# A fused attention and expert kernel: a new head with Ln/Exp roots, a first table layer on ScalarE, and no filler matmuls before the first row maximum

## The chip, the cores and the metric

The kernel runs on the 8 cores of one Trainium2 chip, one program on all of them, each on 4 of the 32 images. The metric is the device time of the slowest core in microseconds (us); lower is better. In a core, TensorE (PE) multiplies, VectorE (DVE), ScalarE (ACT) and GpSimd (POOL) work elementwise, and SyncE (SP) issues transfers. The engines run apart from one another and meet at semaphores.

## What is computed

For each of 32 images with 375 tokens of 64 features:

```python
scores = x @ score_proj                      # one score per token
top_idx = top_k(scores, 187)                 # the better half, in order
h = x[top_idx] * sigmoid(scores[top_idx])
n = layernorm(h)
q, k, v = split(n @ qkv_w.T + qkv_b)         # 8 heads of 8
attn = (q / |q|) @ (k / |k|).T * exp(min(logit_scale, log 100))
rel  = sign(d) * log1p(|d|)                  # d: distance of two tokens
bias = relu(rel @ mlp1_w.T + mlp1_b) @ mlp2_w.T + mlp2_b
h = h + (softmax(attn + bias) @ v) @ proj_w.T + proj_b
xn = layernorm(layernorm(h)) * gamma + beta
y  = sum over the 2 chosen of 8 experts: w_e * (gelu(xn @ W1[e] + b1[e]) @ W2[e] + b2[e])
out = h + y
```

## The kernel before

Each core takes its 4 images in one pass whose order is written out by hand for each engine. The 187 kept tokens of an image stand in two tiles of 94 partitions. Every engine runs its own list in order; an instruction that waits holds all that stand behind it on that engine.

**The head** (to the first row maximum). POOL builds an identity `ident` and the table `before`, fills `V` with zeros (L328) and multiplies tokens by the score weights (`prod`, L334). DVE sums them to scores (`sum_score`, L623). PE lays the scores of one image out in a row (`scores_row`, L1048), DVE compares each token with the row to get its rank (`rank_column`, L630) and writes a one-hot matrix (`place_column`, L636), and PE multiplies by that to gather the kept tokens in order (`gather`, L1060). ACT copies them out (`gathered_tokens`, L405, and an Exp for the sigmoid, L408). DVE gates them (`gate_step`, L645 on), takes mean and variance (`moments`) and their root (`ln_step`), and normalises (`normalise`, L691). PE transposes (L1071), ACT copies (L413), PE multiplies by the q, k, v weights (L1082), ACT squares and copies (L420, L421), DVE sums squares and takes roots (`len_step`, L700 on) and scales the heads (`scale_heads`, L722). Images 0 and 1 are groups of one image each, images 2 and 3 form the third group.

**Roots.** Each root is 11 instructions (`rsqrt`): a shift and a subtraction on the bits, then three Newton rounds of three:

```python
elif n % 3 == 2:
    scalar_tensor_tensor(t, y, -0.5, y, mult, mult)
elif n % 3 == 0:
    tensor_tensor(t, t, v, mult)
else:
    scalar_tensor_tensor(y, t, 1.5, y, add, mult)
```

**The bias table.** PE multiplies the log distances by the first layer (L1252), ACT applies Relu (L398), PE the second layer (L1261), ACT writes `dist` and `dist16` (L519), DVE splits them into two f16 parts (L909, L913). SP stores the rows to DRAM (L289) and reads them back shifted, one row per partition, as `bias_q` (L291) and `bias_k` (L293). The first row maximum needs `bias_q`, the first logits `bias_k`.

**Attention.** The scaled heads are split in three f16 parts (ACT L426 and L433, POOL L351) and transposed (PE `transpose_heads`, L1096; ACT L439, DVE `transposed_keys`, L735). `row_max` (PE L1113, L1115) makes the logits once for their row maximum (DVE `split_max`, L742, 8 per image); `queries_less_max` (PE L1124, ACT L444) turns them again with the maximum in; `logits` (PE L1140, L1143) makes the transposed logits, 8 per image, and ACT takes Exp (L451). `weigh` (L1158) and what follows make the attention output. The images overlap: while image b is in `logits`, image b+1 is in `row_max`. The experts come last (L1207, L1230).

**Fillers.** `keep_awake(n)` (L1241) issues n matmuls of 128x128 whose result nobody reads. There are 7 in f32 at the start, 30, 10, 12, 26 and 10 in f16 between the first gathers and the first row maximum, and 4 behind each `row_max` of image 0 with 8 more at the end.

## Time and profile before

| | us |
|---|---|
| median of 3 runs | 117.04 (116.85 to 117.09) |
| the profiled execution | 115.78 |
| its span on the page's core, core 7 | 114.0 |
| spans of the eight cores | 112.4 to 114.0 |
| PE, DVE, ACT, POOL busy | 98.0, 90.9, 50.0, 30.5 |

The span runs from a core's first instruction to its last; 1.8 us of the profiled execution lie outside it. All times below are from the span's start. A row of the timeline gives start, duration, engine, line, operation, result and operands, how many instructions were merged (x), and in brackets how long the engine had stood idle and what ended that.

### The profile page before, as it was taken

To read this page: it belongs to the slowest core of one execution; us is meant where nothing else is said; L and a number is where in the kernel's file an instruction comes from. 1 tells how busy PE (TensorE), PEld (TensorE's weight loads), DVE (VectorE), ACT (ScalarE), POOL (GpSimd) and SP (SyncE) were. 2 spreads that over 40 slices of the span, in tenths; PEclk is the share of its full clock that TensorE was granted. 3 is DMA by queue.
4 is the path that set the end of the run, shared out by engine and by line. 5 is a ranking of instruction groups with operands and counts; after the bars stand their busy time and mean duration, and the time that the engine had idled before them with its cause. 6 is when DMAs were issued, how large, how long until landed. Compare 5 with 4: busy or idle time off the path is not lost. (4 is left out here: it accounts for less than half of the span.)

```text
span 114.0 us, 2521 instructions; the slowest of 8 cores (112.4 to 114.0 us)
## 1 busy us (share of the span) xinstructions
PE 98.0 (86%) x871; PEld 71.4 (63%) x871; DVE 90.9 (80%) x371; ACT 50.0 (44%) x133; POOL 30.5 (27%) x63
## 2 busy tenths in 40 slices
PE   2919999999686979788899899998999999999950
PEld 2814554899584656554378346864785688888840
DVE  4727958995979999667973875798979989999992
ACT  4101132312167316843179216542778956537230
POOL 7983090000040000400013950000000006668720
PEclk9999999999999999999999999999999999999995
...
DMA packets 8220, 2.63 MB, mean 23 GB/s; under 512 B 5531, under 2 KB 8196, under 8 KB 8208
## 3 DMA queue, kind: packets, MB, share of 16 engines
...
q10 hardware_dynamic: 1110, 0.01, 0.6%
q8 instruction: 7, 0.11, 0.4%
...
HBM read 2.27 MB, written 0.21 MB: 22 GB/s over the span
## 5 line engine op out<-in xcount | busy, mean ns | idle before, releaser
L742 DVE TENSOR_REDUCE stack<-s 94x2 f16<-94x374 f32 x32 | 17.0, 546 | 3.5 <-PE s L1115 3.2
L451 ACT ACTIVATE P<-s 94x376 f32<-94x376 f32 (+1 forms) x32 | 15.1, 476 | 6.9 <-PE s L1143 6.8
L377 POOL TENSOR_TENSOR yw<-yw 94x256 f32<-94x256 f32 (+2 forms) x18 | 9.1, 504 | 30.8 <-DVE yw L853 29.9
L1140 PE MATMUL s<-bias_k,flip 96*94 96x376 f16 (+1 forms) x64 | 15.9, 329 | 1.5 <-ACT qT L444 0.7
L1241 PE MATMUL s<-ident 128*128 128x128 f16 (+1 forms) x142 | 14.3, 261 | 2.3 <-POOL ident L320 2.3
L1241 PEld LDWEIGHTS s<-ident 128*128 128x128 f16 (+1 forms) x142 | 12.8, 132 | 3.2 <-POOL ident L320 2.3
L351 POOL TENSOR_TENSOR stack<-qn,stack 94x128 f16<-94x128 f32 x8 | 3.2, 424 | 41.9 <-ACT stack L426 41.9
L1113 PE MATMUL s<-bias_q,flip 96*94 96x374 f16 x32 | 11.0, 342 | 3.0 <-DVE stack L742 1.8
L498 ACT ACTIVATE hT<-s,b1c 128x188 f32<-128x188 f32 x32 | 11.2, 418 | 3.1 <-PE s L1207 2.9
L1143 PE MATMUL s<-qT,kT 128*94 128x188 f16 (+1 forms) x64 | 10.4, 243 | 0.0
L1115 PE MATMUL s<-kT,qT 128*94 128x374 f16 x32 | 10.3, 323 | 0.0
L1230 PE MATMUL s<-w,hT 128*94 128x64 f32 x96 | 10.0, 249 | 0.0
L1230 PEld LDWEIGHTS s<-w,hT 128*94 128x94 f32 x96 | 8.8, 162 | 1.4 <-issue 1.1
L1143 PEld LDWEIGHTS s<-qT,kT 128*94 128x94 f16 (+1 forms) x64 | 7.8, 122 | 2.5
L1140 PEld LDWEIGHTS s<-bias_k,flip 96*94 96x94 f16 (+1 forms) x64 | 6.2, 122 | 4.5 <-ACT qT L444 1.5
L1113 PEld LDWEIGHTS s<-bias_q,flip 96*94 96x94 f16 x32 | 3.8, 120 | 7.5 <-DVE stack L742 4.7
L735 DVE COPY kT<-s 32x376 f16<-32x376 f16 x16 | 5.6, 349 | 3.6 <-ACT qT L439 3.2
L1060 PEld LDWEIGHTS MA<-X,onehot 125*94 125x94 f32 x48 | 6.1, 221 | 2.8 <-issue 2.3
L1158 PE MATMUL MB<-P,V 93*32 93x188 f32 (+1 forms) x128 | 7.8, 332 | 0.0
L1207 PE MATMUL s<-xsT,w1s 128*128 128x188 f16 x64 | 7.8, 245 | 0.0
L444 ACT ACTIVATE qT<-s 128x376 f16<-128x376 f16 x4 | 1.9, 483 | 11.6 <-PE s L1124 11.6
L1060 PE MATMUL MA<-X,onehot 125*94 125x65 f32 x48 | 6.7, 310 | 0.3 <-DVE onehot L636 0.3
...
## 6 DMA issues: line engine op xcount, KB each, us to landing
...
bias_q<-dist_rows_dram SPq DMA_DIRECT2D x1, 421.5 KB, 7.3
...
```

The source lines that it names most:

```text
L377: nc.gpsimd.tensor_tensor(yw[:, m, 0:half, :], yw[:, m, 0:half, :], yw[:, m, half:2 * half, :], ALU.add).then_inc(y_sum, 1)
L451: nc.scalar.activation(P[0:rows, pair, 2 * k:2 * k + 2, :].rearrange("p j l -> p (j l)"), s2[0:rows, 512 * k:512 * k + 2 * LQ], ACT.Exp, s ...
L498: nc.scalar.activation(hT[:, e, 2 * b:2 * b + 2, :].rearrange("p t l -> p (t l)"), layer1[n % 4][:, 0:LQ], ACT.Gelu, bias=b1c[:, e:e + 1], ...
L742: nc.vector.tensor_reduce(stack[:, b, half, 0, 2 * j:2 * j + 2, 24:25], s1[0:HALF, 512 * (n % 2):512 * (n % 2) + 2 * NSEL].rearrange("p (h ...
L1060: last = mm(MA[0:HALF, at:at + C + 1], onehot[:, b, c, half * HALF:(half + 1) * HALF], X[:, b, c, :], start=c == 0, stop=c == TC - 1)
L1113: mm(o.rearrange("p (h m) -> p h m", h=2), flip16[:, STEP, :], bias_q[:, 2 * j:2 * j + 2, shear:shear + NSEL], start=True, stop=False)
L1115: mm(o.rearrange("p (h m) -> p h m", h=2), qT1[:, b, g, half * HALF:(half + 1) * HALF], kT[:, b, g, hh:hh + 2, 0:NSEL], start=False, stop= ...
L1140: mm(s2[0:rows, at:at + 2 * LQ].rearrange("p (h l) -> p h l", h=2), flip16[:, r, 0:rows], bias_k[:, h0:h0 + 2, shear + r:shear + r + LQ], ...
L1143: last = mm(s2[0:rows, at + j * LQ:at + (j + 1) * LQ], kT[:, b, g, 2 * k + j, tile * HALF:tile * HALF + rows], qT2[:, g, :], start=False, ...
L1158: last = mm(MB[QW * hh:QW * hh + QW, g * LQ:(g + 1) * LQ], V[0:rows, b, tile, 4 * g + hh, :], P[0:rows, u, hh, :], start=tile == 0, stop=t ...
L1230: last = mm(o[:, (e - at) * C:(e - at + 1) * C], hT[:, e, m, :], w2[:, e, :], start=False, stop=True, skip_group_check=True)
L1241: mm(s2[:, 1536:1664], operand[:, :], operand[:, :], start=True, stop=True)
```

## The change

- **Root.** The Newton rounds for the roots of the three token groups, of the lengths and of the experts' first chunk go from three to one. Their starting value is now ScalarE's: an Ln and an Exp with scale -0.5 (`token_root`, `length_root`, `norm_root`). Ln and Exp lie in one function table, loaded by hand at the start. The length root is folded with the head scale (6 steps for 14), the token root has 4 steps for 12. Experts' chunks 1 and 2 keep the old root.
- **Bias table.** The first layer is one ScalarE Relu with a scale and a bias per partition, over a row of distances read into 96 partitions. The second layer is one product, read twice, forwards and backwards, out of PSUM.
- **Weights.** The host turns the q, k, v, output and expert weights; their four transposes and three copies in the kernel go, and fewer transfers bring them.
- **Scores.** X of images 0 and 1 is the first transfer on SP, and DVE makes the products of these two itself. The zeros of `kT` come from ScalarE and not from POOL.
- **Order.** The PE, DVE and ACT lists of the head are rewritten. The 88 fillers between the first gather and the first row maximum go; those at the very start are 10 for 7, and those beside `row_max` stay.

The diff, cut to its core:

```diff
-NORMED = 1 + RSQRT
-LENGTHS = 3 + RSQRT
+NORMED = 4
+LENGTHS = 6
+NEWTON = 3
+LENBIG = 2.0 ** 40
+EXP_LN = "natural_log_exp_and_others"
...
 def _(sp):
+    for b in range(2):
+        sp.dma_start(X[:, b, :, 0:C], x_v[b, :, :, :]).then_inc(x_loaded[b], 16)
     sp.dma_start(flip16[:, :, :], shifts).then_inc(flip_loaded, 16)
-    sp.dma_start(wscore[:, :], score_proj.rearrange("f o -> o f").broadcast_to([TP, C])).then_inc(c_wscore, 16)
-    for b in range(B):
+    for b in range(2, B):
         sp.dma_start(X[:, b, :, 0:C], x_v[b, :, :, :]).then_inc(x_loaded[b], 16)
-    for half in range(2):
-        sp.dma_start(w_raw[:, half, :], qkv_w[half * META:(half + 1) * META, :]).then_inc(c_qkvw, 16)
...
+    sp.dma_start(w_qkv[:, :], w_qkv_t).then_inc(c_qkvw, 16)
...
-    sp.dma_start(wp_raw[:, :], proj_w).then_inc(c_projw, 16)
...
     nc.gpsimd.memset(V[0:HALF, :, :, :, D:D + 1].rearrange("p b t h o -> p (b t) (h o)"), 1.0).then_inc(const_pool, 1)
-    nc.gpsimd.memset(kT[:, :, :, :, :].bitcast(f32), 0.0).then_inc(const_pool, 1)
...
 def _(act):
-    act.dma_start(rel[:, :], rel_log).then_inc(c_rel, 16)
-    act.dma_start(m1t[:, :], mlp1_w.rearrange("m c -> c m"), allow_slow_non_contiguous=True).then_inc(c_m1t, 16)
+    act.dma_start(wscore[:, :], score_proj.rearrange("f o -> o f").broadcast_to([TP, C])).then_inc(c_wscore, 16)
+    act.dma_start(m1[:, :], mlp1).then_inc(c_m1, 16)
+    act.dma_start(rel[:, :], rel_log.rearrange("(o n) -> o n", o=1).broadcast_to([META, REL])).then_inc(c_rel, 16)
+    nc.scalar.preload_act_table_set(EXP_LN)
     act.wait_ge(const_pool, 5)
     nc.scalar.activation(ident16[:, :], ident[:, :], ACT.Copy).then_inc(const_act, 1)
-    act.dma_start(m1b[:, :], mlp1_b.rearrange("(m o) -> m o", o=1)).then_inc(c_m1b, 16)
-    act.dma_start(m2t[:, :], mlp2_w.rearrange("h m -> m h"), allow_slow_non_contiguous=True).then_inc(c_m2, 16)
+    act.dma_start(m2t[:, :], mlp2_t).then_inc(c_m2, 16)
...
-
-    act.wait_ge(c_m1b, 16)
-    for r in range(2):
-        act.wait_ge(const_pe, r + 1)
-        nc.scalar.activation(hid[:, r * REL:(r + 1) * REL], s2[0:META, 512 * r:512 * r + REL], ACT.Relu,
-                             bias=m1b[:, :]).then_inc(const_act, 1)
+    zeroed = kT[:, :, :, :, :].rearrange("p b g h l -> p (b g h l)").bitcast(f32)
+    nc.scalar.activation(zeroed, ident[:, 0:1].broadcast_to(list(zeroed.shape)), ACT.Copy,
+                         scale=0.0).then_inc(keys_zeroed, 1)
+
+
+    act.wait_ge(c_rel, 16)
+    act.wait_ge(m1_bias, 1)
+    nc.scalar.activation(hid[:, :], rel[:, :], ACT.Relu, bias=m1b[:, :], scale=m1[:, 1:2]).then_inc(const_act, 1)
+
...
         b0, count = GROUPS[g]
...
+    def token_root(g):
+
+        t = slice(2 * GROUPS[g][0], 2 * GROUPS[g][0] + kept(g))
+        act.wait_ge(ln_steps, NORMED * g + 1)
+        nc.scalar.activation(ln_l[:, t], ln_v[:, t], ACT.Ln).then_inc(ln_root, 1)
+        act.wait_ge(ln_root, 2 * g + 1)
+        nc.scalar.activation(ln_y[:, t], ln_l[:, t], ACT.Exp, scale=-0.5).then_inc(ln_root, 1)
+
...
+    act.wait_ge(const_dve, 2)
+    act.wait_ge(const_pe, 1)
+    nc.scalar.activation(dist[:, :], MB[0:H, 0:REL], ACT.Identity, bias=m2bs[:, :],
+                         scale=KSCALE).then_inc(const_act, 1)
+    nc.scalar.activation(dist16[:, 2, 1:1 + REL], reversed_dist, ACT.Identity, bias=m2bs[:, :],
+                         scale=KSCALE).then_inc(const_act, 1)
     gathered_tokens(0)
-
-    act.wait_ge(const_dve, 2)
-    for r in range(2):
-        act.wait_ge(const_pe, 3 + r)
-        nc.scalar.activation(dist[:, :] if r == 0 else dist16[:, 2, 1:1 + REL],
-                             s2[0:H, 1024 + 512 * r:1024 + 512 * r + REL], ACT.Identity,
-                             bias=m2bs[:, :], scale=KSCALE).then_inc(const_act, 1)
+    token_root(0)
     gathered_tokens(1)
-
-    act.wait_ge(const_pe, 8)
-    nc.scalar.activation(w_qkv[0:C, 0:2 * META], MB[0:C, 0:2 * META], ACT.Copy).then_inc(const_act, 1)
-    nc.scalar.activation(w_proj[0:C, :], MB[0:C, 192:192 + C], ACT.Copy).then_inc(const_act, 1)
-    nc.scalar.activation(b1c[:, :], MB[:, 256:256 + E], ACT.Copy).then_inc(const_act, 1)
     normed_tokens(0)
+    token_root(1)
     queries_keys_values(0)
     act.wait_ge(const_dve, 5)
     nc.scalar.activation(qk_scale[:, 0, :], ls[:, :], ACT.Exp).then_inc(const_act, 1)
+    length_root(0)
     act.wait_ge(const_pool, PADS)
     high_parts(0)
...
+    dve.wait_ge(c_m1, 16)
+    nc.vector.scalar_tensor_tensor(m1b[:, :], m1[:, 0:1], 0.0, m1[:, 2:3], ALU.mult, ALU.add).then_inc(m1_bias, 1)
+
+    dve.wait_ge(c_wscore, 16)
+    for b in range(2):
+        dve.wait_ge(x_loaded[b], 16)
+        nc.vector.tensor_tensor(prod[:, b, :, :], X[:, b, :, 0:C],
+                                wscore[:, :].rearrange("p (o f) -> p o f", o=1).broadcast_to([TP, TC, C]),
+                                ALU.mult).then_inc(own_products, 1)
+        sum_score(b)
     for c in range(TC):
         rank_column(0, c)
     for c in range(TC):
...
         rank_column(1, c)
     for c in range(TC):
         place_column(1, c)
-    sum_score(2)
-    sum_score(3)
+
+    dve.wait_ge(const_act, 3)
+    nc.vector.tensor_copy(dist16[:, 0, 1:1 + REL], dist[:, :]).then_inc(const_dve, 1)
     for i in range(3):
         gate_step(0, i)
     moments(0)
-    for n in range(NORMED):
+    ln_step(0, 0)
+    sum_score(2)
+    sum_score(3)
+    for n in range(1, NORMED):
         ln_step(0, n)
-        if n % 3 == 1 and n < 3 * TC:
-            rank_column(2, n // 3)
     normalise(0)
-
-    dve.wait_ge(const_act, 4)
-    nc.vector.tensor_copy(dist16[:, 0, 1:1 + REL], dist[:, :]).then_inc(const_dve, 1)
+    rank_column(2, 0)
+    rank_column(2, 1)
     for i in range(3):
         gate_step(1, i)
+    rank_column(2, 2)
     dve.wait_ge(const_dve, 3)
     nc.vector.tensor_tensor(dist16[:, 1, 1:1 + REL], dist[:, :], dist16[:, 0, 1:1 + REL], ALU.subtract).then_inc(const_dve, 1)
     moments(1)
     dve.wait_ge(c_ls, 16)
     nc.vector.tensor_scalar(ls[:, :], ls[:, :], LOG100, None, ALU.min).then_inc(const_dve, 1)
-    for n in range(5):
+    ln_step(1, 0)
+    for c in range(TC):
+        place_column(2, c)
+    len_step(0, 0)
+    len_step(0, 1)
+    for n in range(1, NORMED):
         ln_step(1, n)
-        if n < TC:
-            place_column(2, n)
-    for n in range(LENGTHS):
+    for n in range(2, LENGTHS):
         len_step(0, n)
-        if n + 5 < NORMED:
-            ln_step(1, n + 5)
     scale_heads(0)
     normalise(1)
     for c in range(TC):
...
         if n == 2:
             add_attention(1)
             norm_moments(0)
-        if n >= 4:
-            for i in range(3 * (n - 4), 3 * (n - 3)):
-                norm_step(0, i)
+        if n == 3:
+            norm_step(0, 0)
+    for i in range(NEWTON):
+        norm_step(0, 1 + i)
     norm_tokens(0)
     norm_parts(0)
...
             mm(s2[:, 1536:1664], operand[:, :], operand[:, :], start=True, stop=True)
     pe.wait_ge(const_pool, 5)
-    keep_awake(7, ident)
+    keep_awake(10, ident)
     pe.wait_ge(const_pool, 8)
     pe.wait_ge(const_dve, 1)
     scores_row(0)
-    pe.wait_ge(c_rel, 16)
-    pe.wait_ge(c_m1t, 16)
-    for r in range(2):
-        mm(s2[0:META, 512 * r:512 * r + REL], m1t[:, :], rel[:, r * REL:(r + 1) * REL], start=True,
-           stop=True).then_inc(const_pe, 1)
-        if r == 0:
-            scores_row(1)
+    pe.wait_ge(c_m2, 32)
+    pe.wait_ge(const_act, 2)
+    mm(MB[0:H, 0:REL], m2t[:, :], hid[:, :], start=True, stop=True).then_inc(const_pe, 1)
+    scores_row(1)
     gather(0)
-
-    pe.wait_ge(c_m2, 32)
-    for r in range(2):
-        pe.wait_ge(const_act, r + 2)
-        mm(s2[0:H, 1024 + 512 * r:1024 + 512 * r + REL], m2t[:, :], hid[:, r * REL:(r + 1) * REL],
-           start=True, stop=True).then_inc(const_pe, 1)
-        if r == 0:
-            scores_row(2)
+    scores_row(2)
     gather(1)
-    pe.wait_ge(c_qkvw, 32)
-    pe.wait_ge(c_projw, 32)
-    for r in range(2):
-        nc.tensor.transpose(MB[0:C, r * META:(r + 1) * META], w_raw[:, r, :], ident[0:META, 0:META]).then_inc(const_pe, 1)
...
-
-    pe.wait_ge(const_act, 5)
-    keep_awake(30)
-    pe.wait_ge(const_act, 8)
-    pe.wait_ge(c_qkvb, 16)
+    pe.wait_ge(c_qkvw, 16)
     transpose_tokens(0)
-    keep_awake(10)
     queries_keys_values(0)
-    keep_awake(12)
     gather(2)
+    pe.wait_ge(const_act, 4)
     scores_row(3)
-    keep_awake(26)
     transpose_tokens(1)
-    keep_awake(10)
     queries_keys_values(1)
     transpose_heads(0)
...
     pe.wait_ge(const_pool, PADS)
+    pe.wait_ge(keys_zeroed, 1)
...```

PE, from the first scores to the second gather (`s<-ident,X` is a scores row, `MA<-X,onehot` a gather). Before:

```order
L1241 MATMUL s<-ident 128x128 x7
L1048 MATMUL s<-ident,X 125x125 x3
L1252 MATMUL s<-rel,m1t 96x374
L1048 MATMUL s<-ident,X 125x125 x3
L1252 MATMUL s<-rel,m1t 96x374
L1060 MATMUL MA<-X,onehot 94x65 x6
L1261 MATMUL s<-hid,m2t 8x374
L1048 MATMUL s<-ident,X 125x125 x3
L1261 MATMUL s<-hid,m2t 8x374
L1060 MATMUL MA<-X,onehot 94x65 x6
```

Now, and on to the first row maximum (L1191, L1193):

```order
L1319 MATMUL s<-ident 128x128 x10
L1126 MATMUL s<-ident,X 125x125 x3
L1329 MATMUL MB<-hid,m2t 8x374
L1126 MATMUL s<-ident,X 125x125 x3
L1138 MATMUL MA<-X,onehot 94x65 x6
L1126 MATMUL s<-ident,X 125x125 x3
L1138 MATMUL MA<-X,onehot 94x65 x6
L1149 MATMUL s<-ident,xn 64x94 x2
L1160 MATMUL s<-w_qkv,xnT 94x192 x2
L1138 MATMUL MA<-X,onehot 94x65 x6
L1126 MATMUL MB<-ident,X 125x125 x3
L1149 MATMUL s<-ident,xn 64x94 x2
```

Three of the four table products are gone, the third scores row still stands ahead of the second gather, and no filler stands between the pieces.

DVE, from the moments of image 0 (BN_AGGR) to the gate of image 1 (`egate`). Before:

```order
L662 BN_AGGR mv<-stats 94x2 x2
L684 TENSOR_SCALAR ln_v<-mv 94x2
L669 TENSOR_SCALAR ln_i<-ln_v 94x2
L630 SCALAR_TENSOR_TENSOR flags,rank<-s,X,before 125x375
L671 TENSOR_SCALAR ln_y<-ln_i 94x2
L673 SCALAR_TENSOR_TENSOR ln_t<-ln_y 94x2
L675 TENSOR_TENSOR ln_t<-ln_t,ln_v 94x2
L630 SCALAR_TENSOR_TENSOR flags,rank<-s,X,before 125x375
```

Now:

```order
L702 BN_AGGR mv<-stats 94x2 x2
L735 TENSOR_SCALAR ln_v<-mv 94x2
L663 TENSOR_REDUCE X<-prod 125x3 x2
L724 SCALAR_TENSOR_TENSOR ln_t<-ln_y 94x2
L726 TENSOR_TENSOR ln_t<-ln_t,ln_v 94x2
L728 SCALAR_TENSOR_TENSOR ln_y<-ln_t,ln_y 94x2
L744 TENSOR_SCALAR xn<-hsel,mv,ln_y 94x64 x2
L670 SCALAR_TENSOR_TENSOR flags,rank<-s,X,before 125x375 x2
L685 TENSOR_SCALAR egate<-egate 94x2
```

The sums of images 2 and 3 moved behind the variance of image 0, where DVE waits for ScalarE's Ln and Exp; the ranks of image 2 moved behind the normalisation.

## Rows read from the trace of the kernel before

**Rows 1.** Busy us by stretch: PE, PEld, DVE, ACT, POOL, PEclk, DMA share, GB/s; core 7.
```profile
41.60:60.00 18.40, 15.70 (x130) 9.92 (x130) 14.78 (x65) 9.74 (x26) 1.70 (x6) 1.00 0.01 2
60.00:110.00 50.00, 47.98 (x493) 35.60 (x491) 42.34 (x176) 28.31 (x77) 16.16 (x34) 1.00 0.02 4
```
**Rows 2.** Timeline of PE, core 7.
```profile
2.27 3.35 PE L1241 MATMUL s<-ident 128*128 128x128 f32 x14 [2.27 <-POOL ident L320]
8.15 0.96 PE L1048 MATMUL s<-ident,X 125*125 125x125 f32 x3 [2.54 <-DVE X L623]
...
12.94 2.18 PE L1060 MATMUL MA<-X,onehot 125*94 125x65 f32 x12
...
21.54 3.38 PE L1241 MATMUL s<-ident 128*128 128x128 f16 x30
...
27.10 1.17 PE L1060 MATMUL MA<-X,onehot 125*94 125x65 f32 x12
...
28.48 1.62 PE L1241 MATMUL s<-ident 128*128 128x128 f16 x26
...
34.97 0.33 PE L1113 MATMUL s<-bias_q,flip 96*94 96x374 f16 x1 [0.22 <-DVE kT L735]
...
41.60 0.34 PE L1124 MATMUL s<-ident,stack 94*128 94x94 f16 x4
...
79.31 0.34 PE L1124 MATMUL s<-ident,stack 94*128 94x94 f16 x4 [0.45 <-DVE stack L742]
```
**Rows 3.** Timeline of PE, core 6.
```profile
20.25 3.30 PE L1241 MATMUL s<-ident 128*128 128x128 f16 x30
```
**Rows 4.** Core 6 by stretch: us, PE busy (x), PEclk, DMA share, GB/s.
```profile
22.00:23.00 1.00, 1.00 (x13) 0.50 0.00 0
23.00:24.00 1.00, 1.00 (x17) 0.83 0.07 16
```
**Rows 5.** Timeline of DVE, core 7.
```profile
9.15 0.61 DVE L630 SCALAR_TENSOR_TENSOR flags<-s,X,before 125x375 f16<-125x375 f32 x1 [0.63 <-PE s L1048]
...
10.75 0.77 DVE L636 TENSOR_SCALAR onehot<-place,rank 125x188 f32<-125x188 f32 x3
...
15.70 1.30 DVE L645 TENSOR_SCALAR egate<-egate 94x2 f32<-94x2 f32 x1 [1.25 <-ACT egate L408]
...
18.38 0.17 DVE L684 TENSOR_SCALAR ln_v<-mv 94x2 f32<-94x2 f32 x1
...
21.93 0.53 DVE L691 TENSOR_SCALAR xn<-hsel,mv,ln_y 94x64 f32<-94x64 f32 x2
...
27.05 0.42 DVE L700 TENSOR_REDUCE len_v<-sq 94x32 f32<-94x256 f32 x1 [1.40 <-ACT sq L420]
...
28.13 0.19 DVE L673 SCALAR_TENSOR_TENSOR len_t<-len_y 94x32 f32<-94x32 f32 x1
...
30.35 0.42 DVE L722 TENSOR_TENSOR qn<-qkv,qk_factor 94x256 f32<-94x256 f32 x1
...
39.82 1.72 DVE L742 TENSOR_REDUCE stack<-s 94x2 f16<-94x374 f32 x3 [0.16 <-PE s L1115]
```
**Rows 6.** Timeline of POOL in the head, core 7: its two large memsets.
```profile
5.29 1.80 POOL L328 MEMSET V<- 94x2048 f32 x1
...
14.23 2.75 POOL L345 MEMSET kT<- 128x3008 f32 x1
```
**Rows 7.** Timeline of SP: the store and the load of the bias rows.
```profile
23.79 0.28 SPq L289 DMA_DIRECT2D dist_rows_dram<-dist  x1
25.37 0.33 SPq L291 DMA_DIRECT2D bias_q<-dist_rows_dram  x1
```
**Rows 8.** The transfers by line: KB, and us from issue to landing.
```profile
bias_q<-dist_rows_dram SPq DMA_DIRECT2D x1, 421.5 KB, 7.1
```
**Rows 9.** Timeline of ACT, core 7.
```profile
27.28 0.20 ACT L531 ACTIVATE qk_scale<-ls 94x8 f32<-94x8 f32 x1
...
35.32 1.04 ACT L504 ACTIVATE w1raw<-w1raw 128x1024 f32<-128x1024 f32 x1
```

More of the change, by code:

```diff
@@ L71, in normed @@
 def normed(c):
-    return sum(4 * tiles(k) + 3 + RSQRT for k in range(c))
+    return sum(4 * tiles(k) + 3 + root(k) for k in range(c))
 def passed(eng, sem, value):
@@ L330, in _ @@
             pool.wait_ge(c_wscore, 16)
-            for b in range(B):
+            for b in range(2, B):
                 pool.wait_ge(x_loaded[b], 16)
@@ L543, in _ @@
             queries_less_max(0)
-            for u in range(3):
-                exps(0, u)
+            exps(0, 0)
+            token_root(2)
+            exps(0, 1)
+            exps(0, 2)
             high_parts(1)
@@ L580, in _ @@
                     normed_out(1)
+                if u == 6:
+                    norm_root(0)
             queries_less_max(3)
@@ L587, in _ @@
                     normed_out(2)
+            nc.scalar.preload_act_table(ACT.Gelu)
+            act.wait_ge(c_projw, 16)
             for b in range(B):
@@ L932, in _ @@
                 transposed_keys(0, hh)
-            for n in range(4):
-                len_step(1, n)
+            len_step(1, 0)
+            len_step(1, 1)
             for n in range(8):
@@ L940, in _ @@
             moments(2)
-            for n in range(NORMED):
+            ln_step(2, 0)
+            for n in range(2, LENGTHS):
+                len_step(1, n)
+            scale_heads(1)
+            for n in range(1, NORMED):
                 ln_step(2, n)
-                if n + 4 < LENGTHS:
-                    len_step(1, n + 4)
-                if n + 4 == LENGTHS - 1:
-                    scale_heads(1)
             normalise(2)
@@ L952, in _ @@
                 split_max(1, n)
-                if n >= 3:
-                    len_step(2, n - 3)
-            for n in range(5, LENGTHS):
+                if n in (5, 6):
+                    len_step(2, n - 5)
+            for n in range(2, LENGTHS):
                 len_step(2, n)
@@ L1007, in _ @@
             weight(0, 0)
-            for i in range(NORMED - 4):
+            for i in range(RSQRT - 3):
                 norm_step(2, 4 + i)
@@ L1015, in _ @@
             weight(0, 2)
-            for i in range(NORMED - 4, 10):
+            for i in range(RSQRT - 3, 10):
                 choose(1, i)
```

162 lines of the change are left out of this document (104 added, 58 removed).

## The prediction

> **What bounds the kernel now.** I read the busy times by stretch first. From 60 us on PE is busy 48.0 of 50.0 us, from 41.6 to 60 us 15.7 of 18.4 [rows 1]: behind the head PE is the bound, and it can only be reached earlier, not shortened by cheaper roots. So I went through the timelines of the head, up to PE's first `row_max` at 34.97 us and its first `queries_less_max` at 41.60 [rows 2]. There no engine is full; a chain runs through all of them: score, rank, gather, gate, root, transpose, product, root, heads, transpose. What shortens this chain moves the end. The reader should see four holds in it.
>
> First, PE waits at 8.15 for the score [rows 2], which stands behind POOL's fill of `V`, 5.29 to 7.09 [rows 6]. Second, the first gather starts at 12.94, though the last one-hot column was written by 11.52 [rows 2, 5]: table products stand ahead of it. Third, the gate of image 0 is a step on 94x2 values and takes 1.30 us; it ends at 17.00, just when POOL's fill of `kT` ends, 14.23 + 2.75 [rows 5, 6]. Fourth, the roots: variance to normalised tokens takes 18.38 to 22.46, squares to scaled heads 27.05 to 30.35 [rows 5].
>
> The clock is the fifth thing. On core 6 the granted clock is 0.50, its lower level of 1.2 GHz, while 30 fillers take 0.11 us each, and rises in the stretch from 23 to 24 us, 3 us after the fillers began [rows 3, 4]. On core 7 PEclk reads 1.00 throughout, but the durations say otherwise: 30 fillers at 21.54 take the same 0.11 us each, 26 at 28.48 take 0.06; a gather takes 2.18 us at 12.94 and 1.17 at 27.10 [rows 2]. PE runs the head at 1.2 GHz, and is at 2.4 GHz only behind the 30 fillers: 3 us after they began on core 6, under 5.5 us on core 7. I take 3 to 4.5 us as what the row maxima will run slow.
>
> **The sum, in times of core 7.**
>
> 1. *First scores row.* The new product and sum on DVE cost less than 0.42 + 0.42 us (a 94x256 product took 0.42 [rows 5]) and end near 6, if X lands by 5. PE however first does 10 fillers: 14 instructions took 3.35 us, so 20 take 4.8 and end at 7.05 [rows 2]. Scores row at 7.05 for 8.15: 1.1 us earlier.
> 2. *Gather 0.* Ranks begin 1.0 us behind the row's start (8.15 to 9.15) and columns end 2.4 us later [rows 2, 5]: 10.45. Now only one table product, ahead of scores row 1, stands near it, and both fit before 10.45. Gather at 10.45 for 12.94: 2.5 earlier.
> 3. *Gate 0.* `kT` is now filled by ACT: 128x3008 at the rate of 128x1024 in 1.04 us is 3.05 us [rows 9], from about 3.5 to 7, and the Relu behind it is done at 7.5, before PE asks. The hold of 1.15 us goes (1.30 less about 0.15, as the step on `ln_v` behind it takes 0.17). Gate ends at 17.00 - 2.5 - 1.15 = 13.35. The variance follows 1.4 us later (17.00 to 18.38), 14.75.
> 4. *Root 0.* In place of 11 steps: Ln and Exp on ACT, 0.20 each [rows 9] and 0.1 for each of three handovers, beside which the sums of images 2 and 3 (0.6) run; then 3 steps of 0.19 and 0.53 [rows 5]. 2.0 us: tokens at 16.75 for 22.46, 5.7 earlier.
> 5. *Gather 1, gate 1.* The gain does not hold for image 1. Scores row 2 stands ahead of gather 1 on PE and waits for the sum of image 2, at 15.3. Then 0.96 + 2.18: 18.45; ACT's copy and Exp, 0.6: gate 1 at 19.05. Behind it DVE does 1.4 us to the variance, plus one rank (0.6) and a table part (0.5): 21.6.
> 6. *Heads 0.* ACT's list has the root of image 1 ahead of the squares of image 0, so the squares wait for 21.6, then Ln and Exp: sum of squares on DVE at 22.6 for 27.05. From there 0.42 + 0.18, ACT's Ln and Exp 0.5 beside three Newton steps, four steps at 0.22: heads at 24.9 for 30.35, 5.4 earlier.
> 7. *First row maximum.* Heads to `row_max` took 4.6 us with a fast PE. Now PE is slow: about 3.1 us of its pieces lie here (transposes, q, k, v, heads, gather 3), and slow to fast is 2.18 to 1.17. That is up to 2.6 us more; part lies beside ACT and DVE, and I take 1.8. `row_max` at 31.3 for 34.97: 3.7 earlier. The bias rows don't hold it: the last table part leaves DVE near 20.9 for 23.7, store and load take 1.6 + 7.1 [rows 7, 8], landing 29.6.
> 8. *The eight row maxima* took 6.6 us. At 1.2 GHz one of them with its four fillers is 2 x 0.32 + 4 x 0.11 = 1.08 us on PE, against 0.57 on DVE [rows 5]. Slow for 3 to 4.5 us, as above, that is three to four maxima; the rest follow DVE at about 0.65, and 0.6 for DVE's last one. 7.3 us: `queries_less_max` at 38.6 for 41.60. **3.0 us earlier.**
> 9. *Behind it.* PE's wait of 0.45 us at 79.31 stands behind DVE's nine root steps between row maxima [rows 2]; those go, and `norm_root` lies on ACT where it would wait for PE. A like wait for image 1 is worth 0.2. `token_root(2)`, 0.4 us between ACT's first Exps, costs up to 0.2. Net 0.5 earlier. The length roots behind image 0 are hidden by ACT's order (the copies of the heads stand behind Exps) and count nothing; without that cover they would give 1 more.
>
> Sum: 3.5 us. The profiled execution of 115.78 would be 112.3. It lies 1.26 us under the median of the runs, 117.04; against that: **113.5 us**.
>
> **Bounds of what no row shows.** The two products on DVE run while POOL fills `V`. The nearest row is the gate step, which a POOL memset held to its end [rows 5, 6]. If it held the products as well, they would start at 7.09, the scores row at 7.9 instead of 7.05, and the sum would be 2.6 us, 114.4. I take no hold, since the gate is a step with one input in SBUF and a scalar, and a product has two. The Trainium skill, "SBUF — State Buffer", section "Who interferes with whom", says that a VectorE instruction with two SBUF inputs contends only with a GpSimd instruction that reads SBUF, and a fill reads nothing: by that rule there is no hold and 113.5 stands; no row here shows such a pair. X of image 0 costs something only if it lands later than 6.2; it is the first transfer now, and when it was the third, POOL did not wait for it at 7.09 [rows 6]. Step 7's 1.8 lies between 0.6 and 2.6, step 8's clock between nothing and all eight maxima slow (9.7 us).
>
> **The rivals.**
>
> *The head keeps nearly all it gains*, 17 in 100. If PE gets fast earlier, or its slow pieces lie beside others, `row_max` starts at 30.1, held by bias rows and keys, and the maxima take 6.6: 4.9 earlier there, 5.4 in all, 111.6 us. For it: PE was slow in the head before and cost little. Against: gather 3 now stands directly ahead of `row_max`.
>
> *The head gives back more*, 18 in 100: the hold on the products, a late X, or ACT's and DVE's lists waiting on each other (`token_root(1)` holds the squares). 1.0 to 1.5 us less: 114.4 to 115.
>
> *The clock stays low*, 8 in 100, on the other side. The 88 fillers were what brought it back, at 21.5 to 26 [rows 2]; now nothing like them lies between the gathers and `row_max`. Its price: all eight maxima slow end at 31.3 + 9.7 = 41.0, which leaves 0.6 of gain; and the 15.7 busy us of PE to 60 then stretch by about half a microsecond per microsecond of slow clock. With the 0.5 of step 9 that is 115.9 at 41 us, so it decides against the change when the clock stays low more than 2.3 us beyond: at 7 us beyond, 119.4. For it: 9 us of f32 work from 12 to 21.5 did not raise the clock. Against: the maxima with their fillers are f16 and back to back, like the 30 fillers that did.
>
> *The change moves only work beside the chain*, 2 in 100: 117. The four holds speak against it [rows 2, 5, 6]: each is followed at once by the chain's next step.
>
> **The numbers.** Forecast 55 in 100, with 112.6 to 114.4 of its own. The range takes in the larger gain and the smaller one, and stops short of the low clock: 111.3 to 115.5. A difference of 0.2% (0.23 us) is about what a measurement of this kernel can tell. Faster 0.91, the same 0.02, slower 0.07.
>
> **What would show it.** In the profile after: scores row at 7.0, gather 0 at 10.4, a gate step of 0.15 us, the first scaled heads near 25, gather 3 at 2.2 us, the first bias product of `row_max` near 31.3, its first three or four groups of fillers at 0.11 us each and the last at 0.06, `queries_less_max` near 38.6, and the same distance from there to the end less half a microsecond. I am wrong if the heads come later than 26.5, if the row maxima take over 8.5 us, or if the distance from 41.60 to the end grows.

## The result, and the profile after

| | before | changed | changed, timed again |
|---|---|---|---|
| median, us | 117.06 (beside the changed kernel) | 111.41 (110.82 to 112.74) | 111.98 |
| ratio to before, 95% interval | | 0.951 [0.942, 0.960] | 0.960 [0.954, 0.966] |
| profiled run: span of the slowest core | 114.0 | 109.1 | 110.6 |

Faster by 4.7 to 5.8 us by the ratios, where 3.5 were forecast. Profile against profile it is 115.78 to 110.82, 5.0 us. The ratios leave out executions in which one die was slowed (of x6 below, two of six are left, 122.01 and 123.69), the medians are over all.

Timeline of PE, core 5 (the slowest) of the changed kernel; it answers to [rows 2]:
```profile
2.27 4.27 PE L1319 MATMUL s<-ident 128*128 128x128 f32 x20 [2.27 <-POOL ident L326]
8.30 0.56 PE L1126 MATMUL s<-ident,X 125*125 125x125 f32 x3 [1.75 <-DVE X L663]
...
11.78 2.18 PE L1138 MATMUL MA<-X,onehot 125*94 125x65 f32 x12 [1.25 <-DVE onehot L676]
16.62 0.99 PE L1126 MATMUL s<-ident,X 125*125 125x125 f32 x3 [2.66 <-DVE X L663]
17.40 2.07 PE L1138 MATMUL MA<-X,onehot 125*94 125x65 f32 x12
...
28.92 2.15 PE L1138 MATMUL MA<-X,onehot 125*94 125x65 f32 x12
30.87 0.52 PE L1191 MATMUL s<-bias_q,flip 96*94 96x374 f16 x1
...
31.50 0.63 PE L1319 MATMUL s<-ident 128*128 128x128 f16 x4
...
33.47 0.39 PE L1319 MATMUL s<-ident 128*128 128x128 f16 x4
...
37.40 0.34 PE L1202 MATMUL s<-ident,stack 94*128 94x94 f16 x4
```
PE waits 1.75 us for the score, behind all 20 fillers. Then the forecast's picture is there: the gather at once behind its one-hot columns, gather 3 slow (2.15 us) right ahead of `row_max`, and the fillers of the maxima at 0.63 for four, later 0.39.

Timeline of DVE, the same core ([rows 5]):
```profile
7.41 0.36 DVE L956 TENSOR_TENSOR prod<-X,wscore 125x192 f32<-125x192 f32 x1 [1.73 <-DMA X<-in_x_dram]
...
14.54 0.22 DVE L685 TENSOR_SCALAR egate<-egate 94x2 f32<-94x2 f32 x1 [0.23 <-ACT egate L417]
...
16.14 0.17 DVE L735 TENSOR_SCALAR ln_v<-mv 94x2 f32<-94x2 f32 x1
...
17.39 0.53 DVE L744 TENSOR_SCALAR xn<-hsel,mv,ln_y 94x64 f32<-94x64 f32 x2
...
23.30 0.42 DVE L753 TENSOR_REDUCE len_v<-sq 94x32 f32<-94x256 f32 x1
...
25.15 0.42 DVE L784 TENSOR_TENSOR qn<-qkv,qk_factor 94x256 f32<-94x256 f32 x1
...
31.23 0.41 DVE L753 TENSOR_REDUCE len_v<-sq 94x32 f32<-94x256 f32 x1
31.68 0.18 DVE L758 TENSOR_SCALAR len_v<-len_v 94x32 f32<-94x32 f32 x1
31.89 0.55 DVE L804 TENSOR_REDUCE stack<-s 94x2 f16<-94x374 f32 x1
```
In the first row DVE waits 1.73 us for X of image 0; behind it in DVE's list, and still ahead of the ranks, stands the product of image 1, which matters under x0. The gate step is down from 1.30 to 0.22, from variance to normalised tokens it is 1.8 us for 4.1. The last three rows matter further down: DVE's first maximum is taken 1.0 us behind `row_max`'s first product.

Busy us by stretch of the same core (columns as in [rows 1]); the granted clock is the third number from the right:
```profile
22.00:31.00 9.00, 7.34 (x42) 6.68 (x43) 7.20 (x32) 3.88 (x14) 1.16 (x4) 0.50 0.57 93
...
32.00:33.00 1.00, 1.00 (x9) 0.73 (x8) 0.72 (x3) 0.97 (x3) 0.00 (x0) 0.50 0.55 135
33.00:34.00 1.00, 1.00 (x10) 0.75 (x9) 0.75 (x3) 0.97 (x3) 0.00 (x0) 0.84 0.16 35
34.00:35.00 1.00, 1.00 (x12) 0.68 (x9) 1.00 (x4) 1.00 (x3) 0.00 (x0) 1.00 0.03 10
```
The clock is at 1.2 GHz through the head and rises between 33 and 34 us: 0.84 in that stretch puts it at 33.3, 2.5 us behind the first `row_max`.

The four landmarks divide every run below. Times in us of the slowest core; in brackets the distance to the landmark before. The distance from the first product holds a wait that differs from core to core, see x0. The last column is the span's end.

| run | first product | first scaled heads (`qn`) | first `row_max` | `queries_less_max` 0 | end |
|---|---|---|---|---|---|
| before | | 30.35 | 34.97 (4.62) | 41.60 (6.63) | 114.0 (72.4) |
| changed | 7.41 | 25.15 (17.74) | 30.87 (5.72) | 37.40 (6.53) | 109.1 (71.7) |
| x0 changed, again | 8.16 | 26.14 (17.98) | 31.87 (5.73) | 38.93 (7.06) | 110.6 (71.7) |
| x1 fillers in the head's holes | 6.23 | 24.82 (18.59) | 30.54 (5.72) | 37.23 (6.69) | 108.9 (71.7) |
| x2 no fillers in the maxima | 8.20 | 26.24 (18.04) | 31.96 (5.72) | 38.88 (6.92) | 112.7 (73.8) |
| x4 gather 1 first | 6.84 | 23.49 (16.65) | 29.21 (5.72) | 36.10 (6.89) | 107.8 (71.7) |
| x5 `kT` on GpSimd | 7.81 | 28.60 (20.79) | 34.32 (5.72) | 40.82 (6.50) | 112.5 (71.7) |
| x6 roots on VectorE | 7.40 | 29.12 (21.72) | 34.84 (5.72) | 41.64 (6.80) | 122.4 (80.8) |
| y3 x6 with fillers behind the maxima | 7.92 | 29.33 (21.41) | 35.05 (5.72) | 42.55 (7.50) | 115.8 (73.3) |
| y2 X of image 0 alone | 7.04 | 26.89 (19.85) | 33.26 (6.37) | 40.50 (7.24) | 112.2 (71.7) |
| x3 before, without its 88 fillers | | 29.87 | 35.59 (5.72) | 42.51 (6.92) | 114.9 (72.4) |
| y1 before, `kT` on ScalarE | | 30.93 | 35.56 (4.63) | 42.18 (6.62) | 114.6 (72.4) |

### The profile page after: what moved, and what is told of

The parts are those of the page before. It is cut to its first block and busy times, and to the rows that moved or that the text cites. A ratio compares the mean times of both kernels' runs of the same rounds, so it can differ in the third digit from the quotient of the medians.

```text
span 109.1 us, 2290 instructions; the slowest of 8 cores (107.9 to 109.1 us)
## 1 busy us (share of the span) xinstructions
PE 90.6 (83%) x779; PEld 68.0 (62%) x779; DVE 83.8 (77%) x318; ACT 54.1 (50%) x144; POOL 27.0 (25%) x60
## 5 line engine op out<-in xcount | busy, mean ns | idle before, releaser
L804 DVE TENSOR_REDUCE stack<-s 94x2 f16<-94x374 f32 x32 | 16.9, 546 | 5.0 <-PE s L1193 4.5
L1191 PE MATMUL s<-bias_q,flip 96*94 96x374 f16 x32 | 11.4, 357 | 1.7 <-DVE stack L804 0.8
L1138 PE MATMUL MA<-X,onehot 125*94 125x65 f32 x48 | 8.6, 369 | 2.6 <-DVE onehot L676 2.6
L1138 PEld LDWEIGHTS MA<-X,onehot 125*94 125x94 f32 x48 | 8.1, 281 | 3.5 <-DVE onehot L676 3.5
L1319 PE MATMUL s<-ident 128*128 128x128 f16 (+1 forms) x60 | 8.3, 293 | 2.3 <-POOL ident L326 2.3
L1319 PEld LDWEIGHTS s<-ident 128*128 128x128 f16 (+1 forms) x60 | 7.4, 177 | 3.5 <-POOL ident L326 2.3
L1191 PEld LDWEIGHTS s<-bias_q,flip 96*94 96x94 f16 x32 | 4.1, 128 | 5.5 <-DVE stack L804 2.7
L1126 PE MATMUL s<-ident,X 125*125 125x125 f32 x9 | 2.5, 411 | 4.4 <-DVE X L663 4.4
## 6 DMA issues: line engine op xcount, KB each, us to landing
bias_q<-dist_rows_dram SPq DMA_DIRECT2D x1, 421.5 KB, 6.9
```

The source lines that it names most:

```text
L804: nc.vector.tensor_reduce(stack[:, b, half, 0, 2 * j:2 * j + 2, 24:25], s1[0:HALF, 512 * (n % 2):512 * (n % 2) + 2 * NSEL].rearrange("p (h ...
L1138: last = mm(MA[0:HALF, at:at + C + 1], onehot[:, b, c, half * HALF:(half + 1) * HALF], X[:, b, c, :], start=c == 0, stop=c == TC - 1)
L1191: mm(o.rearrange("p (h m) -> p h m", h=2), flip16[:, STEP, :], bias_q[:, 2 * j:2 * j + 2, shear:shear + NSEL], start=True, stop=False)
L1319: mm(s2[:, 1536:1664], operand[:, :], operand[:, :], start=True, stop=True)
```

## The experiments

All edits are to the changed kernel, unless said otherwise. My theory after the result: what the head gains reaches the end whole, but for what a slow PE takes between heads and `queries_less_max`, and that is less than I priced. The rivals: the clock had come back by other means, or one part (the roots, or the `kT` fill) carries it all.

**x0, the changed kernel again** (no edit).

> The changed kernel once more, as the yardstick for the variants beside it. Every theory expects the ratio to the kernel before near 0.951 (111.4 of 117.06 us), and behind queries_less_max the same distance to the end as in its first profile, 71.7 us on the slowest core.

Measured 111.98, ratio 0.960 [0.954, 0.966]. In the two profiled runs of this kernel the first product of the slowest core starts at 7.41 and 8.16, and on the sixteen cores anywhere from 5.42 to 8.24. From there to the heads it is 17.7 to 19.6 us. From the second product, that of image 1, it is 16.7 to 16.8 on fifteen of the sixteen cores and 16.95 on the last. The reason stands in DVE's list: product and sum of image 1 come ahead of the ranks of image 0. DVE, core 0 of x0, where this costs most:
```profile
5.46 0.36 DVE L956 TENSOR_TENSOR prod<-X,wscore 125x192 f32<-125x192 f32 x1 [0.51 <-DMA X<-in_x_dram]
...
8.23 0.36 DVE L956 TENSOR_TENSOR prod<-X,wscore 125x192 f32<-125x192 f32 x1 [2.03 <-DMA X<-in_x_dram]
...
8.90 0.60 DVE L670 SCALAR_TENSOR_TENSOR flags<-s,X,before 125x375 f16<-125x375 f32 x1
```
PE's scores row of image 0 started at 6.70 there, and its ranks begin 2.2 us later. So the head follows the landing of X of image 1. The ranks of image 0 ahead of the second product were not tried.

**x1, fillers in the holes of the head.**
```diff
             gather(0)
+            keep_awake(22)
             scores_row(2)
...
             transpose_tokens(0)
+            keep_awake(4)
             queries_keys_values(0)
+            keep_awake(12)
             gather(2)
```


> The changed kernel with 38 fillers put where PE idles in the new head: 22 behind gather 0, 4 and 12 around the first q, k, v product. Theory A (a low clock in this head lies mostly beside other engines, and costs the chain about 1 us between the heads and the first row maximum): if the fillers bring the clock back by gather 2, heads to first row maximum fall from 5.7 to about 4.7 us, and the whole kernel is 0.5 to 1.2 us faster than the changed one; if the clock does not come back, no change within 0.3 us. Theory B (the clock costs nothing here, and the gain over the forecast came from elsewhere): no change within 0.3 us even with the clock back.

Measured 111.63, ratio 0.956 [0.947, 0.964]: not to be told from x0. The product of the first `row_max` still takes 0.52 us; heads to `row_max` stay at 5.72 or 5.73 on all eight cores. On cores 1 and 6 the granted clock was 1.00 for a while in the head, from 15.8 to 22.6 and from 17.0 to 23.8 us, but 0.50 again ahead of the maxima; on the slowest core, 2, it was 0.50 from 13.0 to 33.4. On core 1 the heads come 15.6 us behind the second product, for 16.7: a slow PE costs something in the head too, there 1.2 us. So the 38 fillers did not keep the clock up to the maxima on any core, and this run decides neither theory for that stretch; x3 does.

**x2, no fillers between the maxima.**
```diff
                 row_max(0, n)
-                keep_awake(4)
-            keep_awake(8)
```


> The changed kernel without the 40 fillers beside the row maxima of image 0. Theory A: these are what brings the clock back at 32 to 34 us; without them PE reaches the logits at 1.2 GHz, the eight maxima still take about 6.5 us (0.64 us each on a slow PE against 0.6 on DVE), but the stage behind is slow for 3 us or more: 1 to 3 us slower than the changed kernel. Theory B: the clock comes back anyway with the maxima's own products and the time stays within 0.5 us.

Measured 114.09, ratio 0.979 [0.973, 0.985]: 2.1 us slower than x0. The maxima themselves take no longer (6.92), but the rest does, 73.8 for 71.7. Core 0 by stretch shows where the clock came back:
```profile
36.00:38.00 2.00, 0.71 (x5) 0.53 (x6) 1.91 (x14) 0.48 (x1) 0.00 (x0) 0.50 0.00 0
...
40.00:41.00 1.00, 1.00 (x6) 0.78 (x5) 0.93 (x5) 0.54 (x2) 0.00 (x0) 0.50 0.00 0
41.00:42.00 1.00, 1.00 (x8) 0.62 (x6) 0.37 (x2) 1.00 (x4) 0.29 (x1) 0.99 0.00 0
```
All eight maxima and the first logits ran at 1.2 GHz, and the clock was up only from 41 us. On six other cores it came up between 41.9 and 44.5. Core 7, the slowest, has a mean reading of 0.99, but its durations say otherwise: a pair of logit products takes 0.83 us until 45.4 and 0.48 behind it. With the 40 fillers the clock was up at 32.4 to 36.1 on all cores of both profiles, so they bring it back some 9 us sooner; that was the part of the filler work worth keeping.

**x3, the old head without its fillers** (an edit to the kernel before: all 88 between the second gather and the first row maximum go).
```diff
-            keep_awake(30)
             transpose_tokens(0)
-            keep_awake(10)
             queries_keys_values(0)
-            keep_awake(12)
...
-            keep_awake(26)
             transpose_tokens(1)
-            keep_awake(10)
```


> The kernel before without its 88 fillers between the first gather and the first row maximum, all else as it was. Theory A: its heads come as before (30.4 us) or up to 0.5 us earlier, since the 30 fillers of 3.4 us stand beside DVE's roots; the slow clock then costs about 1 us to the first row maximum and nothing in the maxima: 0.5 to 1.5 us slower than before, so about 118. Theory B (the fillers hold PE up as much as they help): within 0.3 us of before or faster. A third, the rival of the prediction: 3 us or more slower.

Measured 116.61 beside 116.91, ratio 0.999 [0.995, 1.003]. In the old head the fillers were worth nothing net, as theory B had it; theory A had 0.5 to 1.5 us of loss. Without them the heads come at 29.87, though this core's first score row was a microsecond later than in the profile of before (9.15 for 8.15), so 1.5 us earlier on an equal start; then 1.10 goes between heads and `row_max` (5.72 for 4.62, within 0.01 the same on all eight cores of either profile) and 0.3 in the maxima. The 1.5 us hold against the slowest cores of before, whose clock rose only behind the 30 fillers, at 25.0 to 26.0 us. On cores 1 and 6 it rose at 23.2 and 23.3, and their heads came at 28.77 with the fillers, as early as without (28.87 or 28.88 on four cores of x3). From heads to `row_max` this is the cleanest price of the slow clock: **1.1 us**, and I had taken 1.8.

**x4, gather 1 ahead of scores row 2**, and on DVE the gate steps of image 1 ahead of the ranks of image 2.
```diff
             gather(0)
-            scores_row(2)
             gather(1)
+            scores_row(2)
...
-            rank_column(2, 0)
-            rank_column(2, 1)
             for i in range(3):
                 gate_step(1, i)
+            rank_column(2, 0)
+            rank_column(2, 1)
             rank_column(2, 2)
```


> The changed kernel with gather 1 ahead of scores row 2 on PE, and the gate of image 1 ahead of the ranks of image 2 on DVE. Step 5 of the sum says that scores row 2 holds gather 1 by about 2.5 us (16.3 for 13.8) and the gate of image 1 by as much. If the chain runs through it: gate 1 near 17.9 in place of 20.1, the first heads 1 to 2 us earlier and the whole 0.5 to 2 us faster than the changed kernel. Rival: the ranks of image 2, now later by 0.5 to 1 us, and the bias rows' transfer (landing near 30.5) hold the first row maximum, and the gain is under 0.5 us.

Measured 110.32 beside 116.66, ratio 0.949 [0.942, 0.956], against x0's 0.960: about 1.1% under x0, though the two intervals touch. Against the first timing (0.951) the ratio alone tells nothing; the landmarks do: the heads come 15.6 to 15.8 us behind the second product on all eight cores, for 16.7 to 16.8, and everything behind them is as in x0. PE, core 7:
```profile
13.60 2.18 PE L1138 MATMUL MA<-X,onehot 125*94 125x65 f32 x12 [1.11 <-DVE onehot L676]
16.13 0.99 PE L1126 MATMUL s<-ident,X 125*125 125x125 f32 x3 [0.35 <-DVE X L663]
```
Gather 1 starts at 13.60 for 17.40, and scores row 2 loses nothing, since it waited 2.66 us for DVE anyway. This is the fastest version of the study.

**x5, the fill of `kT` back on POOL.**
```diff
+            nc.gpsimd.memset(kT[:, :, :, :, :].bitcast(f32), 0.0).then_inc(keys_zeroed, 1)
...
-            nc.scalar.activation(zeroed, ident[:, 0:1].broadcast_to(list(zeroed.shape)), ACT.Copy,
-                                 scale=0.0).then_inc(keys_zeroed, 1)
```


> The changed kernel with the zeros of kT filled by POOL again, behind its two small fills. Step 3 says that DVE's gate of image 0 is held until the fill ends: it would start at 14.5 and end near 17.4 in place of 14.8, 2.6 us later. Theory A: image 1's gate has about 1 us of slack behind it (DVE idles 1.08 us before it), so the heads come 1.3 to 2 us later and the whole is 1.2 to 2 us slower than the changed kernel. Rival (the hold is hidden by scores row 2 and gather 1): under 0.5 us.

Measured 114.50, ratio 0.981 [0.975, 0.989]: 2.5 us of the change's 4.7. DVE and POOL of core 2:
```profile
15.48 2.73 DVE L683 TENSOR_SCALAR egate<-egate 94x2 f32<-94x2 f32 x1 [0.23 <-ACT egate L415]
```
```profile
15.45 2.74 POOL L351 MEMSET kT<- 128x3008 f32 x1
```
The gate step starts with the fill and ends with it: 2.73 us for a step that takes 0.22 without. From the second product to the heads it is 19.2 us on most cores, for 16.7: the 2.5 us of the hold reach the heads whole, and the slack that the expectation saw ahead of image 1's gate covers nothing. Before, the step caught only the fill's last 1.3 us.

**y1, that part alone** (an edit to the kernel before: `kT` on ScalarE).
```diff
+            nc.scalar.activation(zeroed, ident[:, 0:1].broadcast_to(list(zeroed.shape)), ACT.Copy,
+                                 scale=0.0).then_inc(keys_zeroed, 1)
...
-            nc.gpsimd.memset(kT[:, :, :, :, :].bitcast(f32), 0.0).then_inc(const_pool, 1)
```


> The kernel before with one part of the change alone: the fill of kT is done by ScalarE early, not by GpSimd at 14.23 us. Theory (the parts are worth something by themselves, since the fill holds the gate step on 94x2 values): the gate step of image 0 goes from 1.30 to about 0.2 us and everything behind it on the chain comes 1.1 us earlier, first scaled heads near 29.2 for 30.35, time 0.9 to 1.1 us below the kernel before, ratio 0.991 to 0.992. Rival (each part shows only with the others, since the 30 fillers at 21.54 and the old order take up what comes earlier): the fillers end at 24.9 whenever the tokens come, heads stay at 30.3 and the ratio is within 0.998 to 1.002. Third possibility: ScalarE's fill delays the hidden layer of the distance table and with it the bias rows; then slower.

Measured 116.73, ratio 1.001 [0.997, 1.005]: nothing. DVE and PE of core 5 say where it goes:
```profile
15.70 0.17 DVE L648 TENSOR_SCALAR egate<-egate 94x2 f32<-94x2 f32 x1 [1.26 <-ACT egate L410]
...
20.81 0.53 DVE L694 TENSOR_SCALAR xn<-hsel,mv,ln_y 94x64 f32<-94x64 f32 x2
```
```profile
21.54 3.38 PE L1245 MATMUL s<-ident 128*128 128x128 f16 x30
24.71 0.52 PE L1075 MATMUL s<-ident,xn 94*64 94x94 f32 x2
```
The gate step is cured and the tokens come 1.1 us earlier, at 20.81 for 21.93 [rows 5]. PE however works off its list, table, gather 1, weight layouts, and then 30 fillers from 21.54, exactly as before [rows 2]; the transposes of tokens come behind them at 24.71, over three microseconds after the tokens. In the old head PE's list was the chain. The same edit is worth nothing there and 2.5 us in the new head. This edit and x3's together, in the old head, were not run.

**x6, the roots back on VectorE**, eleven steps each, in the new order and without any Ln or Exp for them:
```diff
-NORMED = 4
-LENGTHS = 6
+NORMED = 1 + RSQRT
+LENGTHS = 3 + RSQRT
...
-            token_root(0)
...
-                    newton(ln_v[:, t], ln_y[:, t], ln_t[:, t], ln_steps, NORMED * g, n)
+                    rsqrt(ln_v[:, t], ln_i[:, t], ln_y[:, t], ln_t[:, t], ln_steps, NORMED * g + 1, n - 1)
```


> The changed kernel with all roots as 11 steps on DVE again, in the new order of the rest. Step 4 and 6: variance to tokens grows from 1.8 to about 2.7 us for image 0, where 9 more steps stand in a row of 0.2 us each less what the sums hid; lengths take 2.0 us more, with the token root of image 1 (1.6 us more) in front of them, as the order here does not interleave the two. Theory A: heads 3.5 to 4.5 us later, and behind the head another 0.5 to 1.5 us: 4 to 6 us slower than the changed kernel, that is the better part of the change's gain. Rival: the Ln/Exp roots are worth under 2 us and the new order, the table and the fill carry the gain.

Measured 123.78, ratio 1.057 [1.046, 1.068]: slower than before the change, and by the ratios 11.3 us over x0, where 4 to 6 were expected. The head is 3.4 us longer (20.2 us from the second product for 16.8), and then the end lies 80.8 us behind `queries_less_max` for 71.7. Core 5 by stretch:
```profile
46.00:48.00 2.00, 1.11 (x9) 0.67 (x7) 1.84 (x9) 0.85 (x2) 0.00 (x0) 0.82 0.00 0
48.00:50.00 2.00, 2.00 (x9) 1.44 (x8) 1.25 (x4) 0.96 (x2) 0.00 (x0) 0.50 0.03 8
...
60.00:70.00 10.00, 10.00 (x68) 7.04 (x64) 4.29 (x17) 5.77 (x17) 1.60 (x6) 0.61 0.00 1
```
PE was at 2.4 GHz until about 47 us and had its holes there: waits of 0.67, 0.69 and 0.86 us at 41.3, 45.1 and 47.0. The clock fell to 1.2 GHz at 47.3 us and stayed there, with PE busy all the while, until 67.8. All eight cores read 0.50 from 50 to 60 us. In the other five executions of x6 the same program shows both courses side by side: five of the forty cores took 113.2 to 113.5 us at a mean granted clock of 0.88, nearly all others 119 to 122 us, most of them at 0.80 to 0.82. This is my rival with the low clock, at another place than I had put it.

**y3, x6 with 46 more fillers** at those holes. Some write to another place (`at`), so PE also waits a little earlier for the copies of the gathered tokens (`sel_out`):
```diff
-            keep_awake(8)
+            keep_awake(20)
...
             pe.wait_ge(k_loaded, 16 * 2)
+            pe.wait_ge(sel_out, 2 * len(GROUPS))
             for u in range(6):
                 logits(0, u)
+                if u == 4:
+                    keep_awake(10, at=MA[:, 0:128])
+            keep_awake(10, at=MA[:, 0:128])
             transpose_heads(1)
+            keep_awake(14, at=MA[:, 0:128])
             transpose_tokens(2)
```


> The roots stay on VectorE as in x6_roots_on_dve, and PE's holes behind the row maxima of image 0 (0.67, 0.70 and 0.86 us on core 5 between 41 and 48 us, just ahead of the fall of the granted clock to 0.50) are filled: 12 more fillers ahead of queries_less_max(0), 10 ahead of logits(0, 5), 10 ahead of transpose_heads(1) and 14 ahead of transpose_tokens(2), of 0.053 us each. Theory (the fall of the clock, not the roots themselves, costs 7 us behind the head): the granted clock stays at 1.00 behind 41 us on most cores, heads near 29, queries_less_max near 41.6, the distance to the end back from 80.8 to 72 to 74, time near 116 to 117, ratio 0.99 to 1.00. Rival (the roots on VectorE delay the stage behind the head by themselves, and the low clock is a companion): still over 121 us with the clock at 1.00. Third: the fillers do not keep the clock, 0.50 again from 48 us, and the time stays near 123.8.

Measured 117.38, ratio 1.006 [1.002, 1.010], by the ratios 6.0 us under x6. The clock holds, core 5:
```profile
46.00:48.00 2.00, 2.00 (x37) 1.92 (x35) 1.75 (x10) 0.92 (x4) 0.79 (x4) 1.00 0.06 12
48.00:50.00 2.00, 1.75 (x21) 1.30 (x18) 1.88 (x7) 1.57 (x4) 0.00 (x0) 1.00 0.00 0
```
The waits at 45.1 and 47.0 are gone; that of 0.67 us ahead of the first logits still stands, at 42.6, as it does in the changed kernel. So some 6 of x6's 11.3 us over x0 are the clock, and 5.3 are the roots themselves with these fillers. In the profiles of y3 and x0 it is 5.4: 3.4 in the head (21.41 for 17.98), 0.4 in the maxima (7.50 for 7.06) and 1.6 behind them (73.3 for 71.7), where DVE's root steps stand between maxima again.

**y2, X of image 0 alone on its way.**
```diff
                 sp.dma_start(X[:, b, :, 0:C], x_v[b, :, :, :]).then_inc(x_loaded[b], 16)
+                if b == 0:
+                    sp.wait_ge(x_loaded[0], 16)
```


> The changed kernel, but SyncE waits until the rows of image 0 have landed before it issues any other transfer. Theory (the first product on VectorE waits for a transfer that shares the 16 DMA engines with the ones issued behind it): the first product starts at 5.4 us on all cores, where it now starts between 5.4 and 8.2, and the heads follow it, near 23.5 on the slowest core if nothing else arrives late; ratio to the kernel before 1 us under the 0.960 of the repeated run, that is near 0.952. Rival (the spread comes from the start of the transfers themselves, or from the load of rel on ScalarE's queue): the first product keeps its spread up to 7.4 or 8.2, and the rest arrives later still, by about 2 us: the heads then wait for the rows of image 1 to 3 or for w_qkv, ratio 0.965 to 0.975.

Measured 113.46, ratio 0.973 [0.969, 0.977]: 1.5 us worse than x0. The first product still starts at 5.38 on core 0 and 7.04 and 7.42 on cores 7 and 3, so SyncE's later transfers do not hold it up, and the theory of the expectation missed. The second product now waits 2.7 us on core 7 (10.46), and by the order shown under x0 the ranks of image 0 wait with it: the heads still lie 16.4 to 16.7 us behind it on all cores. That is where the time goes. What spreads the landing by 2 us over the cores is open; ScalarE's queue, which loads `rel` at the same time, was not taken away.

## Why the prediction was off

The sign was right, the size was not: 3.5 us forecast, 4.7 to 5.8 measured, the first timing at the very edge of the range (111.4 at the median, 0.951 of 117.04 is 111.3). What failed is the price of the slow clock in steps 7 and 8. I charged 1.8 and 0.7 us for it; on the slowest core the two stretches came out 1.1 us longer and 0.1 us shorter than before. By its steps:

- **Step 1 missed.** The row was forecast at 7.05 "if X lands by 5"; X landed at 7.4 on the slowest core and the row came at 8.30. I had made it the bound that costs only beyond 6.2, and put it at no cost. The 20 fillers took 4.27 us, not 4.8, and held nothing. I also had the ranks follow the scores row alone; they stand behind the product and sum of image 1 as well, which on another core put them 2.2 us behind the row (x0), for the 1.0 that I took.
- **The V fill did not hold the product.** On core 2 the product at 5.44 ran beside POOL's fill and took 0.36 us; on core 5 at 7.41, with the fill over, 0.36 too. DVE and POOL of core 2:
```profile
5.44 0.36 DVE L956 TENSOR_TENSOR prod<-X,wscore 125x192 f32<-125x192 f32 x1 [0.49 <-DMA X<-in_x_dram]
```
```profile
5.29 1.80 POOL L334 MEMSET V<- 94x2048 f32 x1
```
The rule of the Trainium skill, "SBUF — State Buffer", "Who interferes with whom", agrees with this pair of rows, and the rival that hung on the hold is out. The 94x2 gate step with one tensor input was held to the fill's end, 2.73 us in x5.
- **Steps 2 to 4** are right in their distances. Row to gather is 3.48 (forecast 3.4), gate step to variance 1.4, variance to tokens 1.78 for 2.0. They come 1.2 to 1.4 us late, with X.
- **Steps 5 and 6** were priced too high: gather 1 to gate and on to the heads takes 7.75 us from 17.40 to 25.15, where I had 8.64 from 16.26. The last part, squares to heads, is 1.85 for 2.3. So the heads come at 25.15 for 24.9, and the late X is nearly made good.
- **Step 7 was mis-sized.** 5.72 us for the forecast 6.4: the slow PE costs 1.10 where I took 1.8. Nine of the profiled kernels have 5.72 or 5.73, x3 among them, the old head with a slow PE.
- **Step 8 was mis-sized**, and this is the largest miss: 6.53 (x0: 7.06) for the forecast 7.3. Part of it is chance. The clock came back 2.5 us behind the first `row_max` on this core, for the 3 to 4.5 that I took; over the sixteen cores of the two profiles it is 2.2 to 4.5, and the maxima take 6.42 us where it is shortest and 7.18 where it is longest, about 0.3 us for each microsecond (an estimate from these cores). At 3.8 and 3.9, the middle of what I took, they take 6.91 and 6.96, so at an equal clock I was some 0.35 too high. The reason is that I had read the 6.63 of before as the pace of eight maxima. It held a wait:
```profile
37.32 0.36 PE L1113 MATMUL s<-bias_q,flip 96*94 96x374 f16 x1 [0.92 <-DVE stack L742]
```
```profile
35.63 0.42 DVE L700 TENSOR_REDUCE len_v<-sq 94x32 f32<-94x256 f32 x1
36.08 0.18 DVE L705 TENSOR_SCALAR len_v<-len_v 94x32 f32<-94x32 f32 x1
36.29 0.18 DVE L669 TENSOR_SCALAR len_i<-len_v 94x32 int32<-94x32 int32 x1
36.51 0.18 DVE L671 TENSOR_SCALAR len_y<-len_i 94x32 int32<-94x32 int32 x1
```
These are PE and DVE of the kernel before, core 7. Root steps of image 1 stood ahead of DVE's first maximum (36.71, 1.74 us behind `row_max`'s product), and PE waited 0.92 for a free buffer. After the change two of those steps (0.4 us) are gone from that place, and `row_max` itself stands some 0.3 us later against DVE's copies of `kT`, behind the slow gather 3. DVE's first maximum is 1.02 behind, and the slow products fall into time that PE used to wait. That this covers the whole difference is argued from these rows; no run took the steps at 36 us away alone. I counted DVE's root steps at 79 us and overlooked the ones at 36.
- **Step 9** measured 0.7 for 0.5.

From the landmarks: 4.2 us at `queries_less_max` (forecast 3.0) and 0.7 behind it, 4.9 of span. The other 0.7 of the 5.65 between the first medians comes from the profiled runs: that of before lay 1.26 us under its median, that of the changed kernel 0.59. In x0's profile the span is only 3.4 us under that of before, with X 0.8 us later and the maxima at 7.06: single profiles of one kernel lie 1.5 us apart, and the size of the miss rests on the timings.

The rival "keeps nearly all it gains" named nearly the right time (111.6) by a partly wrong way. `row_max` started at 30.87 and not at 30.1, and on nine of the sixteen cores PE was not fast earlier than I took; its other condition, slow pieces that lie beside other engines' work, fits the landmarks. The low-clock rival did not occur in the changed kernel. x6 shows that the clock can fall again behind the maxima, with the same order and longer roots.

One thing in the first part of the prediction does not stand: that in the old head a chain of four holds set the time. y1 and x3 show PE's list, the 30 fillers at its end, standing level with that chain. The prediction says that each hold is followed at once by the chain's next step, and the profile of before has it otherwise: the tokens are done at 22.46 [rows 5], and PE, core 7, takes them up behind the fillers of 21.54:
```profile
24.71 0.52 PE L1071 MATMUL s<-ident,xn 94*64 94x94 f32 x2
```
Cutting one hold alone gave nothing, cutting the fillers alone gave nothing net, and the change, which does both and more, gave about 5 us.
